# Q and K in natural head order, stacked half by half, with a program of its own for the first step

### What does this kernel compute?

```python
normed = _adaln(x, cond, w_adaln1, b_adaln1)       # x: (8, 256, 256)
q = (normed @ wq.T + bq).reshape(B, L, NH, HD)     # NH = 16, HD = 16
k = (normed @ wk.T + bk).reshape(B, L, NH, HD)
v = (normed @ wv.T + bv).reshape(B, L, NH, HD)
scores = einsum('blhd,bmhd->bhlm', q, k) / sqrt(HD)
attn = softmax(where(mask, -inf, scores))
x = x + einsum('bhlm,bmhd->blhd', attn, v).reshape(B, L, D) @ wo.T + bo
normed = _adaln(x, cond, w_adaln2, b_adaln2)
v = x + gelu(normed @ w1.T + b1) @ w2.T + b2
self_feat = concat([v, cond], -1) @ W_self.T + b_self
out = v + relu(self_feat + gat(self_feat, adj, dir=0) + gat(self_feat, adj, dir=1))
```

### What was edited?

- Wq and Wk are laid out in natural head order, so that half k of q or k holds heads 8k to 8k+7. Every stacking DMA moves one slot of eight heads: twice as many DMAs, each half as large, in all steps.
- Step (0) has its own function `first` on every engine. q half 0, k half 0, q half 1 and k half 1 go to four banks, pass by pass; each half is split and stacked when it is there. The first eight score units wait for the first half alone.
- The mask row is stacked early. The norm weights of the graph part (gsq) are loaded between the two halves; ow1, w2 and the rest of gw after both, where ow1 was ahead of all stacking.
- The score units 0 to 7 of sequence 0 go round four banks.
- Fills of QS and KS move: QS[0:64] to VectorE, KS[64:] to GpSimd's start. The low part of ow1 moves from VectorE to GpSimd; its high part on ScalarE moves from the end of step (0) to between the first two groups of maxima.
- The numbers of `warm_up` and `keep_warm` change.

```diff
+        FIRST_QK = (bk[4], bk[0], bk[2], bk[3])
+        def early_bank(j):
+            return bk[j % 4 if j < 8 else j % 2]
...
 sync:
+            def first():
+                sp.dma_start(xt[:], x_view[0]).then_inc(x_in, 16)
...
+                sp.wait_ge(mask_out, 16)
+                sp.dma_start(KS[ROW_MASK:ROW_MASK + 1, :, :].bitcast(F32),
+                             mask_scr[0:1].rearrange("o (x q) -> o x q", x=1).to_broadcast([1, NH, L])
+                             ).then_inc(mask_row_in, 16)
...
+                for k, q_sent, k_sent in ((0, q_early, k_early), (1, q_stack, k_stack)):
+                    sp.wait_ge(hi_done, 2 * k + 1)
+                    stack(QS, 0, qp[:, 0, k], k, q_sent)
+                    sp.wait_ge(hi_done, 2 * k + 2)
+                    stack(KS, 0, kp[:, 0, k], k, k_sent)
+                    sp.wait_ge(rest_done, 2 * k + 1)
+                    stack(QS, 1, qp[:, 1, k], k, q_sent)
+                    if k == 0:
+                        sp.dma_start(gsq_f32, gat_w[:, :, 0:3 * D]).then_inc(w_gsq, 16)
+                sp.dma_start(ow1_f32, ow1_w).then_inc(w_ow1, 16)
+                sp.dma_start(w2_f32, w2_w).then_inc(w_w2, 16)
+                sp.dma_start(gw[:, :, D:], gat_w[:, :, 4 * D:8 * D]).then_inc(w_gat2, 16)
...
-                        if part == r and not (b is None and r == 0 and at > 0):
-                            sp.dma_start(dst[SLOT_ROW[at]:P:STEP].bitcast(F32),
-                                         parts[:, r].bitcast(F32)).then_inc(sent, 16)
+                        if part == r:
+                            for k in range(ND):
+                                sp.dma_start(stack_rows(dst, at)[:, HPT * k:HPT * (k + 1)],
+                                             parts[:, r, k].bitcast(F32)).then_inc(sent, 16)
...
 gpsimd:
+                if a is not None and b is None:
+                    pool.wait_ge(w_hi, 5)
+                    nc.gpsimd.tensor_tensor(ow1[1], ow1_f32, ow1[0], ALU.subtract).then_inc(ow1_low, 1)
...
 scalar, step (1, 0):
-                    high_maxima(0)
                     if b is None:
                         act.wait_ge(w_gsq, 16)
                         weight_parts(gsq_f32, gsq[0])
+                    high_maxima(0)
+                    if b is None:
+                        act.wait_ge(w_ow1, 16)
+                        weight_parts(ow1_f32, ow1[0])
                     high_maxima(1)
...
 vector:
+            nc.vector.memset(QS[0:HALF].bitcast(F32), 1.0).then_inc(ones_fill, 1)
             dve.wait_ge(w_col, 16)
...
 tensor:
-            pe.wait_ge(w_col, 16)
-            warm_up(15)
...
+            def first():
+                pe.wait_ge(w_col, 16)
+                warm_up(9)
+                pe.wait_ge(ln1, 5)
+                transpose_tokens(bk[5], xt).then_inc(xnT_psum, 1)
...
+                first_pass(0, 0)
+                first_pass(1, 0)
+                pe.wait_ge(w_split, 1)
+                first_pass(0, 1)
+                pe.wait_ge(w_split, 2)
+                first_pass(1, 1)
+                first_pass(0, 2, (nT_lo_early, nT_lo)).then_inc(first_psum, 1)
+                first_pass(1, 2).then_inc(first_psum, 1)
+                for i in (2, 3):
+                    for n in range(3):
+                        last = first_pass(i, n)
+                    last.then_inc(first_psum, 1)
+                pe.wait_ge(w_cond2, 16)
+                conditions(1)
...
+                last.then_inc(quest_psum, 1)
+                pe.wait_ge(w_split, 3)
+                token_product(bk[1], nT, wv, 0)
+                token_product(bk[1], nT, wv, 1).then_inc(v_psum, 1)
...
                         if j == 0:
                             pe.wait_ge(rest_done, 2 * ND * (a + 1))
-                            pe.wait_ge(q_stack, 16 * NSLOT * (a + 1))
                             if b is None:
                                 pe.wait_ge(quest_done, 1)
-                                keep_warm(9, bk[0])
-                            pe.wait_ge(k_stack, 16 * (NSLOT + 1) * (a + 1))
+                                keep_warm(6, bk[0])
+                                pe.wait_ge(mask_row_in, 16)
+                                pe.wait_ge(q_early, 16 * NSLOT)
+                                pe.wait_ge(k_early, 16 * NSLOT)
...
+                        if b is None and 4 <= j < 10:
+                            pe.wait_ge(max_done, j - 3)
...
 host:
-    by_feature = np.arange(D).reshape(HPT, ND, HD).transpose(1, 2, 0).reshape(D)
+    by_feature = np.arange(D).reshape(ND, HPT, HD).transpose(0, 2, 1).reshape(D)
```

More of the change, by code:

```diff
@@ L298, in build, with every_batch @@
         block = ctx.enter_context(nc.Block())
-        def every_batch(eng, step):
-            step(0, None, None)
+        def every_batch(eng, first, step):
+            first()
             step(1, 0, None)
@@ L327, in step @@
             def step(h, a, b):
-                if h is not None:
+                if h is not None and a is not None and b is not None:
                     sp.wait_ge(xnT_psum, h)
                     sp.dma_start(xt[:], of_batch(x_view, h)).then_inc(x_in, 16)
[L332 to L345, removed]
@@ L368, in maxima @@
                                      mxp[0:end - first, max_slot(b, g), r].bitcast(F32)).then_inc(m_stack[g], 16)
[L370 to L375, removed]
+                if a is not None and b is not None:
+                    sp.wait_ge(st_psum, NH * a)
                     stack(QS, Q_SLOTS, qp, 0, (hi_done, 2 * ND * a + ND), q_stack)
                     stack(QS, Q_SLOTS, qp, 1, (rest_done, 2 * ND * a + ND), q_stack)
-                    if b is None:
-                        sp.wait_ge(setup_pool, 4)
                     stack(KS, K_SLOTS, kp, 0, (hi_done, 2 * ND * (a + 1)), k_stack)
                     stack(KS, K_SLOTS, kp, 1, (rest_done, 2 * ND * (a + 1)), k_stack)
-                    if b is None:
-                        sp.wait_ge(mask_out, 16)
                     sp.dma_start(KS[ROW_MASK:ROW_MASK + 1, :, :].bitcast(F32),
@@ L406, in step @@
                     sp.dma_start(x1[:], of_batch(x_view, a)).then_inc(xres_in, 16)
-            every_batch(sp, step)
+            every_batch(sp, first, step)
             rows_out(B - 1)
@@ L438, in setup @@
                         nc.gpsimd.tensor_copy(VB[:, d, c, CV:CW], mask4).then_inc(setup_pool, 1)
+                row_norm(1)
+                nc.gpsimd.memset(s2[:], 0.0).then_inc(setup_pool, 1)
                 pool.wait_ge(w_row, 32)
                 nc.gpsimd.tensor_tensor(bout, bout, row[:, R_BOUT1], ALU.add).then_inc(setup_pool, 1)
+                pool.wait_ge(setup_pool, 6 + ND2 * NC)
+                nc.gpsimd.tensor_tensor(bout, bout, row[:, R_BSELF], ALU.add).then_inc(setup_pool, 1)
                 pool.wait_ge(setup_pool, 7 + ND2 * NC)
-                nc.gpsimd.tensor_tensor(bout, bout, row[:, R_BSELF], ALU.add).then_inc(setup_pool, 1)
-                pool.wait_ge(setup_pool, 8 + ND2 * NC)
             def step(h, a, b):
[L446 to L453, removed]
+                if h is not None and b is not None:
+                    row_norm(h)
                 if b is not None:
@@ L461, in step @@
                 if h is not None and a is not None:
-                    pool.wait_ge(nT_hi, h + 1)
+                    pool.wait_ge(nT_hi, h)
                     nc.gpsimd.tensor_tensor(nT[1], nT_f32, nT[0], ALU.subtract).then_inc(nT_lo, 1)
-                if h is not None and a is None:
-                    setup()
                 if b is not None:
@@ L529, in step @@
                         nc.gpsimd.tensor_tensor(acc[:, t], acc[:, t], o2[:, NT + t], ALU.add).then_inc(acc_done, 1)
-            every_batch(pool, step)
+            every_batch(pool, first, step)
         @block.scalar
@@ L536, in _, with weight_parts, first, high_part @@
             act.wait_ge(w_col, 16)
+            def weight_parts(f32, w):
+                nc.scalar.activation(w, f32, ACT.Copy).then_inc(w_hi, 1)
+            def first():
+                nc.scalar.activation(warm[:, 0:1], col[:, C_IDENT:C_IDENT + 1], ACT.Copy)
+                nc.scalar.activation(QS[HALF:P].rearrange("p h q -> p (h q)"),
+                                     ident[HALF:P, 0:1].to_broadcast([HALF, NH * L]), ACT.Copy,
+                                     scale=0.0).then_inc(zeros_done, 1)
+                act.wait_ge(w_qkv, 16)
+                for n in range(3):
+                    weight_parts(qkvw_f32[:, :, n * D:(n + 1) * D], qkvw[0][:, :, n * D:(n + 1) * D])
+                act.wait_ge(xnT_psum, 1)
+                act.wait_ge(ada_done, 4)
+                for dst, done in ((nT[0], nT_hi_early), (nT_f32, nT_done)):
+                    for k in range(ND):
+                        nc.scalar.activation(dst[:, k], bk[5][:, k * L:(k + 1) * L], ACT.Identity,
+                                             bias=ada[:, 0, 2 + k, 0:1], scale=ada[:, 0, k, 0:1]).then_inc(done, 1)
+                def high_part(i):
```

(186 more changed lines are left out.)

98 lines of the change are left out of this document (56 added, 42 removed).

### What did one profiled run look like?

The page is one execution under the profiler, slowest core; times in us unless marked ns, Lnnn a source line. Parts: engine busy times, 40 slices in busy tenths (PEclk is TensorE's granted clock), DMA queues, the critical chain, the costliest instruction groups (busy, mean ns, idle before and its releaser), DMA issues.

```text
span 445.5 us, 10530 instructions
## 1 busy us (share of the span) xinstructions
PE 418.2 (94%) x3715; PEld 373.2 (84%) x3715; DVE 347.2 (78%) x775; ACT 244.8 (55%) x480; POOL 172.1 (39%) x182
## 2 busy tenths in 40 slices
PE   7869999999999999999999999999999989989995
PEld 7767799889897988789887988789887989679884
DVE  1688369868997799868996799868986899868474
ACT  6345664656646574555647473655647472647223
POOL 6820345043704254133704254233704252324424
PEclk9969999999999999999999999999999999999999
DMA  7790520052002600152003600142002500010000
GB/s 270 250 318 10 167 72 2 22 152 75 24 4 63 181 27 1 29 142 72 24 1 82 162 24 1 46 125 72 24 1 83 137 25 2 26 54 25 0 2 24
DMA packets 19977, 31.46 MB, mean 71 GB/s; under 512 B 2272, under 2 KB 12272, under 8 KB 19696
## 3 DMA queue, kind: packets, MB, share of 16 engines
q1 hardware_dynamic: 19664, 30.60, 23.9%
q10 hardware_dynamic: 288, 0.52, 0.4%
HBM read 16.16 MB, written 2.11 MB: 41 GB/s over the span
## 4 chain that ended last, share of the span: by engine, by line
issue 38%; PE 28%; POOL 17%; DVE 11%; ACT 3%; DMA 2%; POOLq 1%; SPq 0%; ACTq 0%; DVEq 0%
PE bk L1098 6%; POOL hT_lo_part L459 4%; POOL s L499 3%; PE bk L1225 3%; PE bk L1123 3%; PE bk L1186 3%; PE bk L1256 2%; PE bk L1157 2%; PE bk L1107 2%; PE bk L1127 2%; POOL x L468 1%; DVE mx L815 1%; POOL x L492 1%; DMA KS<-mask_scratch 1%; DVE nT_hi L1062 1%
## 5 line engine op out<-in xcount | busy, mean ns | idle before, releaser
L815 DVE TENSOR_REDUCE mx<-bk 128x2 f32<-128x512 f32 x128 | 84.1, 683 | 7.1 <-PE bk L1157 6.7
L1157 PE MATMUL bk<-KS,QS 126*128 126x256 f32 x256 | 54.3, 300 | 6.4 <-DVE mx L815 4.3
L479 POOL TENSOR_TENSOR adj_i<-adj_i,edge 128x880 f32<-128x880 f32 x8 | 15.3, 1918 | 99.9 <-DVE cnt L841 99.9
L1186 PE MATMUL bk<-QS,KS 128*128 128x256 f32 x256 | 53.7, 302 | 0.2
L663 ACT ACTIVATE cw_f<-bk 128x512 f32<-128x512 f32 x64 | 36.3, 596 | 29.0 <-PE bk L1186 28.1
L1157 PEld LDWEIGHTS bk<-KS,QS 126*128 126x128 f32 x256 | 39.9, 196 | 10.7 <-DVE mx L815 7.8
L499 POOL TENSOR_TENSOR s<-s,mx 128x320 f32<-128x320 f32 x32 | 23.4, 730 | 60.7 <-DVE mx L971 60.7
L1186 PEld LDWEIGHTS bk<-QS,KS 128*128 128x128 f32 x256 | 37.7, 189 | 9.6 <-issue 5.9
L663 ACT ACTIVATE PT_late<-bk 128x512 f32<-128x512 f32 x64 | 36.3, 596 | 6.9 <-PE bk L1186 6.1
L459 POOL TENSOR_TENSOR hT_lo_part<-hT_lo_part_f,cw 128x512 fp32r<-128x512 f32 x24 | 32.0, 1335 | 17.0 <-DVE cw L866 16.8
L553 ACT ACTIVATE hT_lo_part_f<-bk,col 128x256 f32<-128x256 f32 x64 | 26.8, 472 | 15.8 <-PE bk L1098 15.1
(11 more groups left out here) (173 smaller groups left out, 1127.7 us busy)
## 6 DMA issues: line engine op xcount, KB each, us to landing
QS<-qp SPq DMA_DIRECT2D x23, 256.0 KB, 4.1
KS<-kp SPq DMA_DIRECT2D x23, 256.0 KB, 3.7
adj_i<-in_adj SPq DMA_DIRECT2D x8, 440.0 KB, 3.4
xt<-in_x SPq DMA_DIRECT2D x8, 256.0 KB, 3.2
x<-in_x SPq DMA_DIRECT2D x8, 256.0 KB, 2.7
out<-acc SPq DMA_DIRECT2D x8, 256.0 KB, 2.2
ow_lo_f<-in_ow_w SPq DMA_DIRECT2D x1, 1280.0 KB, 10.3
gw<-in_gat_w SPq DMA_DIRECT2D x1, 1024.0 KB, 6.8
```

The source lines that it names most:

```text
L815: nc.vector.tensor_reduce(mx[:, t, n:n + 2], S_BK[j % 2][:].rearrange("p (h q) -> p h q", h=2), AX_X, ALU.max).then_inc(max_done, 1)
L1157: last = mm(S_BK[j % 2][:, i * L:(i + 1) * L], QS[0:SCORE_K, n + i, t * P:(t + 1) * P], KS[0:SCORE_K, n + i, :], start=True, stop=True)
L1186: last = mm(ST_BK[n % 2][:, t * L:(t + 1) * L], KS[:, n, t * P:(t + 1) * P], QS[:, n, :], start=True, stop=True)
```

### What were the times without the change?

| | |
|---|---|
| time, median of 3 | 447.48 us (447.33 to 447.92) |
| the profiled execution's own time | 447.29 us |
| its span in the profile | 445.5 us |
| TensorE busy | 418.2 us, 94% |
| VectorE busy | 347.2 us, 78% |
| ScalarE busy | 244.8 us, 55% |
| idle of TensorE before score matmuls, all | 6.4 us, of which 4.3 us until VectorE's maxima |
| DMA share in 0 to 8.5 / 8.5 to 14.2 / 14.2 to 22.8 us | 0.71 / 0.86 / 0.76 |

### What happened to the run time?

Change in run time: +1.8%.

The changed kernel takes 455.44 us (454.79 to 456.23, 4 runs) against 447.40 us for the kernel before on the same chip: a ratio of 1.018, 95% interval 1.016 to 1.0199. It is 8.0 us slower, where -6 us was forecast. The profiled execution took 456.23 us; its span is 454.4 us, 8.9 us above the 445.5 us of before.

What follows compares the result with a forecast made beforehand. The first 35 us, run once, were taken as bound by a DMA, the late mask row. Gains of 5 us to the first score and 1.2 us after it, less 0.3 us for ow1, made -6 us: 441.5 us, between 438.5 and 445.0.

Steps and rivals of the forecast that it cites:

- The first failed step: Kernel start: TensorE's own order sets the first score, at about 21 us instead of 26.2, a gain of 5 us.
- The second failed step: First score to first shifted score: four banks and less pause cut 9.0 us to 7.5 to 8, gaining 1.2 us.
- 0.3 us for ow1: Between two groups of maxima: ScalarE's 2.32 us for ow1 wait for a later load; 0.3 us taken off the gain.
- the mask row "behind weights": Before the first score: KS mask row, issued at 20.40 us, lands 5.76 us later behind weights, holding the score to 26.2.
- ow1 "ahead of the stacking": Kernel start: ow1 stood ahead of the stacking; moving it is part of the 5 us gain to the first score.
- kept to the end: Later steps: their order stays, so what the start gains lasts to the end, -6 us.
- The strongest way to the other side: Seven later steps: three more KS issues, 1.84 us each step, lose 12.9 us, giving 454.4 us; slower got chance 0.06.

### Why was the prediction wrong?

**The cause.** The change is 8.0 us slower because it moved a fill of GpSimd's and the loads of weights at the start, not because of halves, natural order or four banks. With GpSimd's fill of KS held back until VectorE had normalised the first x, the kernel took 450.3 instead of 455.44 us, so the fill alone is 5.1 us. With ow1 loaded at its old place alone it took 452.94 us (2.5 us), with w2 and the rest of gw loaded behind the rows of maxima alone 454.26 us (1.2 us). With all three, and with halves, natural order and four banks left in, it took 444.59 us: 10.9 us less than the change, more than the parts together, since the two waits for loads hide each other, and 2.7 us less than the kernel before. What halves, natural order or four banks give each was not run.

**The first failed step: a first score at about 21 us, 0.7 us of it because the 6.03 us of warm-up would no longer hold the transposes back.** The first score came at 28.77 us, later than the 26.20 us of before. The warm-up did end earlier, but the transposes started at 11.06 instead of 8.66 us. VectorE's fill of QS[0:64], from 1.66 us on for 3.47 us, put its statistics at 5.05 instead of 4.13 us. Then GpSimd's fill of KS[0:64], which had run from 13.34 us, ran from 7.03 to 10.54 us, and the two normalising operations that began at 7.12 us ended at 11.00 us: 3.88 instead of 0.73 us, and 0.74 us again with the fill behind them and nothing else moved. With that, the transposes started at 7.92 us, just the 0.7 us earlier that had been forecast. The Trainium skill, "SBUF — State Buffer", section "SBUF: two separate sides", says that VectorE and GpSimd share one port pair, and that of a GpSimd operation and a VectorE operation that needs the pair, the one that starts first has it for its whole length while the other blocks; the trace agrees, since the fill started first and the normalising ended 0.46 us after it did. TensorE stood idle for 4.25 us, was then granted 0.50 of its clock to 19.50 us, and took 3.42 instead of 1.85 us for the conditions. The first projection started at 19.50 instead of 14.22 us. How much of the clock was lost by the pause, and how much by the shorter warm-up ahead of it, is not shown. The diff showed the fill's new place; it was not laid beside VectorE's timeline.

**The second failed step: 7.5 to 8 us from the first score to the first shifted one, with 0.3 us for ow1.** It took 15.09 us, against 9.02 before. Four banks did let the first six units of scores run close together (28.77 to 31.2 us). But the load of ow1 (1280 KB), at 5.81 us before, was now issued at 27.90 us, and w2 and gw (1024 KB each) right behind it. ScalarE waited for ow1 until 37.81 us, between two groups of maxima, and the first rows of maxima, 4 KB each, issued at 34.29 us, landed right behind the last of these weights, at 43.8 us. Before, rows issued at 32.66 us had landed by 35.22 us, when the queue was nearly through with its load (DMA share 0.14 in that time). Neither load explains it alone: with w2 and gw held back the first exponential waited for ow1 until 41.26 us, and with ow1 early the first shifted score waited for the rows behind w2 and gw until 40.56 us. The Trainium skill, "DMA: Bandwidth & Descriptors", section "Queues, rings and completion order", says that each DMA engine takes up the descriptors of a ring in their order; the rows agree, which landed behind all that was issued ahead of them. The prediction had seen a small transfer delayed, and did not ask which small transfer would stand behind the weights next. Nor did it count that ScalarE's work on gsq now came ahead of the first group of maxima: it waited for its load until 32.08 us, and the first maxima, on which TensorE had started at 31.90 us, were copied at 33.47 us.

**A reading that was wrong from the start: the mask row "behind weights", ow1 "ahead of the stacking".** In the kernel before, ow1 stood ahead of the stacking in the program, but it was out of the way in time: issued at 5.81 us and 10.3 us to landing, it was there at 16.1 us, the DMA share from 16.8 to 18.0 us was 0.01, and the first stack was issued at 17.29 us. What the mask row stood behind, at 20.40 us, were the six stacks of q and k themselves, 256 KB each (DMA share 1.06 from 20.4 to 22.8 us); the next weights were issued at 22.82 us.

```profile
ow_lo_f<-in_ow_w SPq DMA_DIRECT2D x1, 1280.0 KB, 10.3
17.29 1.44 SPq L360 DMA_DIRECT2D QS<-qp  x2
22.82 0.61 SPq L391 DMA_DIRECT2D gw<-in_gat_w  x1
```

So moving ow1 behind the stacking freed no stack of the kernel before. It left the queue idle where ow1 had been (DMA share 0.18 from 11.1 to 19.5 us, 0.57 with ow1 at its old place) and put 1280 KB where they were in the way.

**The right steps.** The mask row no longer ends the wait for the first score. What is lost or gained up to the first shifted score is kept to the end, as forecast: span less its start is 410.3 us before and 410.5 us after. The strongest way to the other side, issues of KS that push back the later steps, did not happen: six issues take 3.76 instead of 1.84 us, and from 60 to 440 us the score matmuls wait 9.6 us for VectorE (9.7 before) and for no DMA. The 454.4 us that had been given for that case came close to the measured 455.44 us by chance, as the loss lies elsewhere. The early mask row and the halves did bring the first score forward once the fill was out of the way: with the fill moved alone it started at 22.28 us, 3.9 us ahead of before where 5 were forecast.

**The size.** With the fill and the two groups of loads placed otherwise, the kernel is 2.7 us faster than before, not 6; and w2 and the rest of gw stand later there than they did before the change, which may be a part of the 2.7. There the first score starts at 24.03 us, not at 21: the traces show the mask row issued at 18.03 us, after its way through DRAM behind ow1, with stacking waiting for it. From the first score to the first shifted score it takes 9.29 us, not 7.5 to 8: TensorE waits 1.08 us for stacks of the second half of q, and VectorE 1.77 us for ScalarE, which works on gsq from 28.58 us on, as its load came late. None of these waits was taken away by itself; this part is read, not shown. The clock at the start varied: the conditions took 1.85 us in one execution with the fill moved and 3.42 us in one with w2 and gw moved as well, though they run the same instructions up to there. 15 warm-up matmuls in place of 9, with the three edits, left the time at 444.80 us.

### What carries over to other kernels?

When a diff moves a fill or a load "out of the way", lay its new interval over the timeline of every other engine: a 3.5 us fill on GpSimd beside two short VectorE operations cost 5.1 us. For each small DMA on the critical path, add up the bytes that are issued ahead of it and not yet landed; a load taken out of one transfer's way stands in that of the next, so see first, by its landing, that it was in the way at all, and an idle stretch of the queue is where it belongs. Two waits of similar length hide each other, so that taking away either alone shows little (1.2 and 2.5 us here): take away all that are suspected together before the idea itself is judged.

### What did the runs show of the hardware?

The fill held up one kind of VectorE work and not another. Beside GpSimd's fills of KS (9.77 to 16.85 us) the kernel before ran three subtractions of the weights' parts at their usual pace, 1.88 us for three (0.68 us for one with no fill beside it, in the changed kernel):

```profile
9.77 3.51 POOL L426 MEMSET KS<- 64x4096 f32 x1
12.20 1.88 DVE L792 TENSOR_TENSOR qkvw_lo<-qkvw_lo_f,qkvw_hi 128x512 fp32r<-128x512 f32 x3
13.34 3.51 POOL L427 MEMSET KS<- 64x4096 f32 x1
```

The normalising beside the same fill took 3.88 instead of 0.73 us in the changed kernel. It was held and not slowed throughout: of its two equal operations the first, which began during the fill, took 3.57 us, and the second, behind the fill's end, 0.40 us (durations in ns, shortest, median and longest):

```profile
L795 DVE TENSOR_SCALAR xt<-xt,mv,rstd x2: 395/1980/3565, 7.1 to 10.6; 128x256 f32<-128x256 f32 x2
```

A wait at the start can cost more than its length: in the changed kernel 4.25 us of idle TensorE were followed by 8.4 us at a granted clock of 0.50, so that the first projection came 5.28 us later although the transposes came 2.4 us later. The warm-up ahead of the wait was shorter there than before, 9 instead of 15 matmuls, and what that adds is not shown; with the fill moved, the conditions took 1.85 us behind a pause of 1.49 us in one execution and 3.42 us behind one of 0.85 us in another.
